# Two attention and feed-forward layers: the first item prepared half by half, the last half's biases put ahead of its input and its last products split in two

**Profile.** The page is one execution under the profiler, slowest core; times in us unless marked ns, Lnnn a source line. Parts: engine busy times, 40 slices in busy tenths (PEclk is TensorE's granted clock), DMA queues, the critical chain, the costliest instruction groups (busy, mean ns, idle before and its releaser), DMA issues.

```text
span 279.5 us, 6708 instructions; the slowest of 8 cores (277.9 to 279.5 us)
## 1 busy us (share of the span) xinstructions
PE 250.3 (90%) x2378; PEld 126.5 (45%) x2378; DVE 222.9 (80%) x474; ACT 175.9 (63%) x367; POOL 136.0 (49%) x280
## 2 busy tenths in 40 slices
PE   7776989978998999998999999989889999999984
PEld 2432434433444555544553554435344454445553
DVE  3887999989988999897539999998978998871242
ACT  1121067687776878689951377977777777788511
POOL 6110464994691477446831974363705144129252
DMA  5474623346204000033850022524102000000000
GB/s 111 103 215 118 170 107 103 109 108 181 77 1 136 1 4 5 1 96 93 234 152 2 1 59 78 144 67 115 45 1 77 4 4 20 5 4 11 13 20 19
DMA packets 32311, 19.65 MB, mean 70 GB/s; under 512 B 1747, under 2 KB 31507, under 8 KB 32278
## 3 DMA queue, kind: packets, MB, share of 16 engines
q1 hardware_dynamic: 32182, 19.19, 24.8%
q10 hardware_dynamic: 96, 0.03, 0.0%
HBM read 11.28 MB, written 7.67 MB: 68 GB/s over the span
## 4 chain that ended last, share of the span: by engine, by line
PE 59%; DVE 22%; ACT 7%; issue 6%; POOL 3%; DMA 2%; SPq 0%; ACTq 0%; DVEq 0%; POOLq 0%
PE o_bank L717 16%; DVE neg_max L963 13%; PE vec_bank L687 9%; PE act_bank L698 9%; PE vec_bank L848 6%; ACT probs L864 5%; PE act_bank L839 4%; PE o_bank L742 2%; PE act_bank L799 2%; PE act_bank L663 2%; PE act_bank L838 2%; DMA x_all<-in_x 2%; DVE act_sb L1020 2%; PE vec_bank L821 2%; PE act_bank L769 1%
## 5 line engine op out<-in xcount | busy, mean ns | idle before, releaser
L963 DVE TENSOR_REDUCE neg_max<-vec_bank 128x1 f32<-128x512 f32 x256 | 160.7, 683 | 15.6 <-PE vec_bank L687 15.3
L864 ACT ACTIVATE probs<-act_bank 128x512 f32<-128x512 f32 x256 | 136.1, 600 | 40.4 <-PE act_bank L698 39.5
L687 PE MATMUL vec_bank<-qk_stack 64*128 64x512 bf16 x256 | 64.5, 380 | 8.6 <-DVE neg_max L963 5.0
L717 PE MATMUL o_bank<-probs,v_sb 128*32 128x256 f32 x1024 | 70.4, 385 | 0.3 <-ACT probs L864 0.3
L698 PE MATMUL act_bank<-qk_stack 64*128 64x256 bf16 x512 | 50.8, 273 | 3.7 <-ACT probs L864 2.7
L1164 POOL CAST max_parts<-neg_max 128x8 bf16<-128x8 f32 x32 | 6.7, 211 | 69.0 <-DVE neg_max L963 68.7
L717 PEld LDWEIGHTS o_bank<-probs,v_sb 128*32 128x32 f32 x1024 | 31.0, 109 | 17.4 <-issue 5.5
L698 PEld LDWEIGHTS act_bank<-qk_stack 64*128 64x128 bf16 x512 | 17.0, 94 | 39.5 <-issue 15.8
L687 PEld LDWEIGHTS vec_bank<-qk_stack 64*128 64x128 bf16 x256 | 17.8, 93 | 33.3 <-DVE neg_max L963 23.7
L848 PE MATMUL vec_bank<-w,act_sb 128*128 128x128 f32 x128 | 17.3, 283 | 2.4 <-issue 1.5
L839 PE MATMUL act_bank<-hT,w 128*128 128x256 f32 x64 | 18.1, 380 | 0.0
(11 more groups left out here) (100 smaller groups left out, 297.4 us busy)
## 6 DMA issues: line engine op xcount, KB each, us to landing
qk_stack<-qk_dram SPq DMA_DIRECT2D x10, 512.0 KB, 5.8
qk_dram<-parts SPq DMA_DIRECT2D x20, 192.0 KB, 2.5
qk_stack<-qk_dram SPq DMA_DIRECT2D x4, 384.0 KB, 5.0
qk_dram<-parts SPq DMA_DIRECT2D x12, 128.0 KB, 2.4
qk_dram<-parts SPq DMA_DIRECT2D x3, 288.0 KB, 3.6
rows_sb<-in_row_t SPq DMA_DIRECT2D x1, 704.0 KB
trig<-in_trig_t SPq DMA_DIRECT2D x2, 256.0 KB, 5.1
qk_stack<-qk_dram SPq DMA_DIRECT2D x2, 256.0 KB, 4.9
```

Source lines behind the costliest of these rows:

```text
L687: nc.tensor.matmul(vec_slot(("max", m, s))[:, :], q_stack[item % 2][rows, 2 * g + a, qt * P:(qt + 1) * P], k_stack[item % 2][rows, 2 * g + ...
L717: mm = nc.tensor.matmul(o_bank[32 * j:32 * j + 32, 0:HT], v_sb[item % 2][:, kc, col:col + VCOLS], probs[:, e % PBUF, s, a, :], start=kc == ...
L864: nc.scalar.activation(probs[:, u % PBUF, s].rearrange("p a n -> p (a n)"), act_bank[n % ACT_RING][:, :], ACT.Exp, scale=SCALE).then_inc(a ...
L963: nc.vector.tensor_reduce(neg_max[:, n % 2, qt, s:s + 1, a], vec_bank[place % VEC_RING][:, :], AX_X, ALU.max, negate=True).then_inc(vec_re ...
```

**Old kernel.**

| | before |
|---|---|
| median of 3 runs | 280.43 us (280.41 to 281.63) |
| profiled execution | 281.35 us; span of its slowest core 279.5 us |
| spans of the eight cores | 277.9 to 279.5 us, granted clock 1.00 on all |
| PE busy | 250.3 us (90%) |
| DVE busy | 222.9 us (80%) |
| ACT busy | 175.9 us (63%) |
| POOL busy | 136.0 us (49%) |
| chain that ended last | PE 59%, DVE 22%, ACT 7%, issue 6%, POOL 3%, DMA 2% |

**Task.**

```python
x = x + attn_a(_layernorm(x))
x = x + ffn(_layernorm(x))
x = x + attn_b(_layernorm(x))
x = x + ffn(_layernorm(x))
# attn: qkv = x @ qkv_w + qkv_b; rotary on q and k; softmax(q k^T * SCALE) @ v; @ out_w + out_b
# ffn:  h = layernorm(x) * ln_gamma + ln_beta
#       y = silu(h @ w1 + fc1_bias); return x + 0.5 * (y @ w2 + fc2_bias)
#       w1, w2 = (q - 128) * scales
```

**Modification.** At the start the jobs ln_stat, ln_in, x_t and qk of half 1 come 2.5 steps later in the order, so that half 0 goes through them first, with four more useless matmuls between. The identity and the rotary tables are loaded behind the second half of x, the tables only once it has landed. GpSimd takes the rotary sum and the subtraction of the hi part ("split_rest") of half 0, which VectorE did. At the end the four bias matmuls of the last half's first feed-forward product run ahead of that product's input, and its second product runs in two stretches, hidden chunks 0 and 1 for both row blocks, then chunks 2 and 3. Many other jobs get other places in the order; the normalization of half 6 ahead of the feed-forward goes from GpSimd to VectorE, and the row transfers of groups 24 to 27 are issued by ScalarE. The rest of the two tables is left out below.

```diff
@@ -56,11 +56,11 @@
 VEC_RING, ACT_RING, PBUF = 3, 4, 4
 DIRECT = (0, 1)
 SWAP_ON_TENSOR = ()
-ON_VECTOR = {'rope': (), 'rope_sum': (0, 1, 3, 5), 'split_rest': (0, 1), 'split_lo': (0, 1, 5), 'split_mid': (0, 1, 2, 3, 4, 5, 6, 7)}
+ON_VECTOR = {'rope': (), 'rope_sum': (1, 3, 5), 'split_rest': (1,), 'split_lo': (0, 1, 5), 'split_mid': (0, 1, 2, 3, 4, 5, 6, 7)}
 LOADS = ((2, 4), (4, 8))
 PICKED = 0
 PICKS = 2
-WARM_UP = (14, 32)
+WARM_UP = (12,26)
 WARM_STEPS = 10
 PART_DMAS = 6
 HIGH_LOADS = ((0, 2), (2, 8))
@@ -70,57 +70,60 @@
 GAP = 10
 
 MAX_T, O_T = 3.6, 2.85
-CLEAR = 3.4
-WEIGHTS = (19.0, 19.3, 22.9, 23.1, 27.5)
+CLEAR = 6.4
+WEIGHTS = (17.3, 20.0, 21.9, 23.6, 30.5)
 CONSTANTS = (0, 1)
-LAYER = 40.0
+LAYER = 32.0
 PV_T = 1.75
 V_FIRST = 3.2
 
 FIRST = ("ln_stat", "ln_in", "x_t", "qk", "swap", "rope", "rope_sum", "split_hi", "split_rest", "first_parts", "split_mid",
          "split_lo", "other_parts", "stack", "v")
 BY_ITEM = ("low_stack", "high_stack")
-ON_POOL = {'xn': (4, 6), 'hn': (0, 4, 5, 6)}
-ROWS_ON_SYNC = (0, 1, 2, 3, 4, 5, 6, 7, 8, 9, 10, 11, 12, 13, 14, 15, 16, 17, 18, 19, 24, 25, 26, 27, 28, 29, 30, 31)
+ON_POOL = {'xn': (4, 6), 'hn': (0, 4, 5)}
+ROWS_ON_SYNC = (0, 1, 2, 3, 4, 5, 6, 7, 8, 9, 10, 11, 12, 13, 14, 15, 16, 17, 18, 19, 28, 29, 30, 31)
+FC1_BIAS = 21.3
+SECOND = 2.5
+BETWEEN_FIRST = 4
 STORE = 30.45
-SPINS = ((3.2, 2), (6.2, 0), (11.0, 0), (7.8, 0), (9.4, 0), (14.7, 6))
+SPINS = ((5.2, 3), (6.0, 0), (11.5, 0), (7.8, 0), (10.4, 2), (14.5, 7))
 
 BEFORE = {
-    ('ln_stat',): (-1.7, 11.3, 19.18, 15.18, 17.08, 14.78),
-    ('ln_in',): (-0.4, 13.5, 21.5, 17.25, 19.65, 17.2),
...
+    ('ln_stat',): (-0.7, 11.3, 19.18, 14.88, 16.08, 14.38),
+    ('ln_in',): (1.6, 13.5, 21.5, 16.95, 20.15, 17.2),
...
 }
 
 BEHIND = {
...
-    ('h_t',): (11.05, 8.55, 10.45, 8.65, 10.85, 14.45, 17.58, 21.98),
...
-    ('fc2', 0): (16.75, 14.95, 15.55, 13.85, 18.45, 26.15, 29.05, 50.55),
-    ('fc2', 1): (18.46, 14.96, 15.56, 14.36, 24.36, 30.76, 29.56, 62.96),
...
+    ('h_t',): (11.15, 8.85, 11.65, 8.95, 10.95, 13.06, 16.98, 21.98),
...
+    ('fc2', 0): (16.85, 14.85, 15.25, 13.95, 18.35, 25.85, 28.35, 57.15),
+    ('fc2', 1): (18.56, 14.86, 15.26, 14.36, 26.46, 28.36, 30.36, 62.96),
 }
 
 def max_step(m):
@@ -149,11 +152,13 @@
                 if u:
                     at(n - 40, kind)
             else:
-                at(n - 40 if kind != "v" else V_FIRST + u, kind, u)
+                at(n - 40 + (SECOND if u and kind in ("ln_stat", "ln_in", "x_t", "qk") else 0) if kind != "v" else V_FIRST + u,
+                   kind, u)
         if kind == "x_t":
             at(n - 40, "pick_tables")
         if kind == "qk":
-            at(n - 40, "warm_up", 1)
+            at(n - 40 + SECOND + 0.1, "warm_up", 1)
+    at(-36.9, "spin", "before", BETWEEN_FIRST)
     at(-2, "prepare")
     at(CLEAR, "clear", 1)
     for n in CONSTANTS:
@@ -193,6 +198,7 @@
                 early = u < 4 if kind[0] not in BY_ITEM else u < 2
                 half = u - 4 if kind[0] not in BY_ITEM else 2 * u - 3
                 at(time + (0 if early else exp_step(16 * half + 15)), kind[0], u, *kind[1:])
+    at(exp_step(STEPS - 1) + FC1_BIAS, "fc1_bias", HALVES - 1)
     for kind, times in BEHIND.items():
         for u, time in enumerate(times):
             at(time + exp_step(16 * u + 15), kind[0], u, *kind[1:])
@@ -582,12 +588,13 @@
             for h in range(2):
                 rows = x[0, :, HR * D * h:HR * D * (h + 1)]
                 sp.dma_start(flat(x_half(0, h)), rows).then_inc(first_x_loaded[h], 16)
-                if h == 0:
-                    sp.dma_start(ident[:, :], ident_t).then_inc(ident_loaded, 16)
+            sp.dma_start(ident[:, :], ident_t).then_inc(ident_loaded, 16)
             sp.dma_start(w_sb[:, 0, 0:2], w_attn[0, :, 0:2]).then_inc(w_loaded, 16)
             sp.dma_start(columns[:, :], column_t).then_inc(w_loaded, 16)
             for h in range(2):
                 cols = slice(HT * h, HT * h + HT)
+                if h == 0:
+                    sp.wait_ge(first_x_loaded[1], 16)
                 sp.dma_start(trig[:, :, cols], trig_t[:, :, cols]).then_inc(tables_loaded[h], 16)
             for loaded in tables_loaded:
                 sp.wait_ge(loaded, 16)
@@ -829,15 +836,34 @@
                     if u == 0:
                         pe.wait_ge(ffn_weights, 4)
                         pe.wait_ge(bias_parts, 6)
-                    bank = act_slot(job)
+                    bank = act_bank[ACTQ[job] % ACT_RING] if u == HALVES - 1 else act_slot(job)
                     if job[2] == 0:
                         pe.wait_ge(act_read, ACT_READ["h_t", u] + 1)
                     for i in range(2):
                         c = 2 * job[2] + i
                         sums = bank[:, i * HT:(i + 1) * HT]
-                        nc.tensor.matmul(sums, fc1_bias[:, c * P:(c + 1) * P], fill[:, 1, :], start=True, stop=False)
-                        mm = nc.tensor.matmul(sums, w1[:, c * P:(c + 1) * P], hT[:, u % 2, :], start=False, stop=True)
+                        if u != HALVES - 1:
+                            nc.tensor.matmul(sums, fc1_bias[:, c * P:(c + 1) * P], fill[:, 1, :], start=True, stop=False)
+                        mm = nc.tensor.matmul(sums, w1[:, c * P:(c + 1) * P], hT[:, u % 2, :], start=False,
+                                              stop=u != HALVES - 1 or i == 1)
                     mm.then_inc(act_filled, 1)
+                elif kind == "fc1_bias":
+                    for i in range(2):
+                        bank = act_slot(("fc1", u, i))
+                        for c in range(2):
+                            nc.tensor.matmul(bank[:, c * HT:(c + 1) * HT], fc1_bias[:, (2 * i + c) * P:(2 * i + c + 1) * P],
+                                             fill[:, 1, :], start=c == 0, stop=False)
+                elif kind == "fc2" and u == HALVES - 1:
+                    if job[2] == 0:
+                        banks = [vec_slot(("fc2", u, r)) for r in range(HR)]
+                        for i, silu in enumerate(silu_done):
+                            pe.wait_ge(silu, u + 1)
+                            for r in range(HR):
+                                for c in (2 * i, 2 * i + 1):
+                                    mm = nc.tensor.matmul(banks[r][:, 0:P], act_sb[:, u % 2, c, r * P:(r + 1) * P], w2[:, c, :],
+                                                          start=c == 0, stop=c == FC - 1)
+                                if i == 1:
+                                    mm.then_inc(vec_filled, 1)
                 elif kind == "fc2":
                     r = job[2]
                     if r == 0:
```

More of the change, by code:

```diff
@@ L107 @@
-    ('high_stack', 2): (39.8, 38.77, 39.69),
+    ('ln_stat',): (-0.7, 11.3, 19.18, 14.88, 16.08, 14.38),
+    ('ln_in',): (1.6, 13.5, 21.5, 16.95, 20.15, 17.2),
+    ('x_t',): (3.5, 16.1, 23.25, 18.55, 21.25, 18.45),
+    ('qk',): (7.8, 17.6, 24.95, 20.35, 22.25, 20.95),
+    ('swap',): (9.1, 18.3, 28.15, 21.85, 25.15, 22.95),
+    ('rope',): (8.3, 18.0, 27.35, 21.75, 25.25, 20.45),
+    ('rope_sum',): (9.95, 20.05, 28.7, 22.8, 26.8, 21.6),
+    ('split_hi',): (13.4, 20.1, 29.25, 25.55, 28.95, 24.85),
@@ new lines @@
+    ('split_rest',): (14.6, 22.5, 28.95, 25.25, 27.95, 25.45),
+    ('split_mid',): (16.8, 24.0, 35.25, 25.15, 29.55, 28.05),
+    ('split_lo',): (15.5, 25.4, 36.35, 26.45, 28.35, 25.95),
+    ('v',): (10.9, 22.8, 26.95, 26.55, 26.55, 28.35),
+    ('part_out', 0): (15.0, 21.0, 34.95, 27.05, 28.35, 23.25),
+    ('part_out', 1): (16.31, 25.4, 36.26, 29.46, 32.35, 25.76),
+    ('part_out', 2): (16.61, 27.5, 36.27, 29.47, 32.36, 26.86),
+    ('low_stack',): (23.1, 23.18, 21.95),
+    ('high_stack', 0): (29.11, 35.36, 35.17),
@@ L108 @@
+    ('high_stack', 1): (29.72, 36.87, 35.18),
+    ('high_stack', 2): (38.9, 40.07, 42.49),
 }
 BEHIND = {
[L111 to L115, removed]
-    ('h_t',): (11.05, 8.55, 10.45, 8.65, 10.85, 14.45, 17.58, 21.98),
@@ L117 @@
[L117 to L120, removed]
[3 rows of a table removed]
+    ('x_biased',): (-3.4, -6.8, -15.35, -14.55, -0.65, -14.65, -29.65, -22.55),
+    ('attn_t',): (4.45, 4.85, 4.45, 3.45, 4.45, 4.85, 4.65, 5.05),
+    ('out',): (7.15, 5.65, 8.15, 4.55, 6.75, 8.65, 6.35, 11.45),
@@ new lines @@
+    ('post_stat',): (7.26, 5.86, 8.16, 5.46, 6.96, 8.86, 11.76, 11.46),
+    ('ln_post',): (9.27, 6.35, 8.47, 7.45, 9.45, 13.05, 14.17, 20.67),
+    ('h_t',): (11.15, 8.85, 11.65, 8.95, 10.95, 13.06, 16.98, 21.98),
+    ('fc1', 0): (12.45, 10.55, 12.35, 9.75, 11.65, 16.55, 18.71, 36.75),
+    ('fc1', 1): (15.25, 13.05, 12.36, 12.75, 15.05, 18.35, 18.92, 43.86),
+    ('silu', 0): (12.75, 10.95, 14.45, 10.55, 11.35, 17.05, 23.21, 41.55),
+    ('silu', 1): (16.15, 13.45, 14.46, 12.95, 15.55, 18.85, 26.22, 52.76),
[3 rows of a table added]
```

**Outcome.** New time over old: 1.0036, so close to no change.

| | before | after |
|---|---|---|
| median, 20 runs each | 280.95 us | 281.93 us |
| ratio | | 1.0036, 95% interval 1.0020 to 1.0052 |
| runs in which a core's mean granted clock was 0.994 or less | | 12 of 20 |
| median span of a core at full clock | 278.6 us | 278.5 us |
| first score maximum, step 4, last exponential, last residual sum (medians of the cores) | 21.6, 29.0, 260.5, 276.2 us | 21.4, 29.4, 261.4, 276.3 us |

The account below looks back on a forecast made before the run. The prediction took the start as bound by VectorE and the end as one chain. From 280.4 us it took 1.4 for the start and 1.5 for the end, the middle neutral: 277.5 us, range 275.9 to 279.3.

Parts of the forecast that it names:

- The middle is reordered with little net work moved: no gain or loss.: Middle: VectorE gets one 0.6 us normalization, ScalarE four transfers to issue; put at no gain or loss.
- The start gives 1.4 us.: Start: first score could start 2.5 us earlier; with stacks through DRAM and crowded transfers, 1.4 us carried into the middle.
- The bf16 parts were forecast 1.5 us earlier: Start: half 0 going first and GpSimd taking its sum and subtraction were to put the parts 1.5 us earlier.
- The idle time of 2.26 us until the second half of x landed at 6.30 us: Start: VectorE idle because both halves' statistics stand ahead of half 0's normalization; letting half 0 go first was to help.
- GpSimd's sum and subtraction run in parallel with VectorE.: Start: half 0's sum and subtraction, 1.27 and 1.16 us on GpSimd, run beside VectorE's half 1 rotary products, off the path.
- The next item's normalization behind the picks: Start: VectorE waits 1.13 us for this normalization ahead of pick copies the first scores need; moving it behind removes that.
- The other risk named: Start: rotary tables arrive at 11 us, cancelling its gain; with 2.5 us of middle waits, 281.4 us; slower given 0.05.
- The end gives 1.5 us: 0.5 from the biases, 1.0 from the second product.: End, one chain: four biases leave it, about 0.5 us; second product's first half runs during the second activation, 1.0 us.

**Why the prediction was wrong.**

The main cause of the measured loss is one line of the reordering: the row transfers of score groups 24 to 27 are issued by ScalarE and no longer by SyncE. With only this line put back the full change takes 279.99 us, a ratio of 0.9968 to the kernel before instead of 1.0036; with only this line changed, the kernel before becomes 1.0035 times as long (1.0014 to 1.0057).

**"The middle is reordered with little net work moved: no gain or loss."** This step failed and turned the sign. The four transfers were counted as issue work for ScalarE. What counted was what they had held back in SyncE's queue: the 512 KB load of the last item's q. Without them it goes out at 193 to 194 us instead of 208 us, directly behind the 128 and 384 KB of k that TensorE needs first. TensorE then waits in two places.
- On four cores k is issued near 193 us, and the score step that needs it starts 3.0 to 3.3 us later instead of 2.2 to 2.3. TensorE waits 1.1 to 1.8 us there instead of at most 0.8.
- The other four cores issue k near 191.7 us and do not wait for it, but wait 0.4 to 0.8 us at 198 us for 8 KB of row maxima. ScalarE issues these at 193.5 us with and without the line, and only with it are they late, so the delay is in the transfers and not in ScalarE's work.

These waits alone make half of the 1.9 us that the line costs the full change. In the 8 of 20 runs of the full change in which every core kept its clock the median is 281.0 us, 1.0 us more than the 279.99 us with the line put back. The other half comes with a fall of the clock. Two traces with a wait of 1.9 and 1.7 us, one of the full change with one bias sum put back and one of the kernel before with this line alone, show the granted clock at 0.50, 1.2 GHz instead of 2.4, for 3.4 us behind it. The Trainium skill, page "TensorE: Matmul & The Clock Gate", Part 1 (The HAM clock gate), says that the gate sets the clock by how busy TensorE has been; these traces agree, as the level falls behind the thin stretch and rises again in a busy one. In the full change a core was at a mean clock of 0.994 or less in 12 of 20 runs, whose median is 282.35 us, and in the change without this line in none of 11. Such a core took 280.4 us in the median, one at full clock 278.5, and the slowest of eight cores makes the time. The rest of the reordering, which includes the 0.6 us of normalization on VectorE, costs nothing that can be told: start and end in the old order gave 0.9976 (0.9957 to 0.9995), with all of the new order but this line 0.9968 (0.9954 to 0.9981).

**"The start gives 1.4 us."** This failed too. Alone it gave a ratio of 0.9990 (0.9971 to 1.0010), and a typical core lost: 279.0 us against 278.6. The bf16 parts were forecast 1.5 us earlier; they came 0.6 us earlier on the slowest core, at 18.5 us instead of 19.15, and up to 1.0 us later on the others, where they had been complete at 17.5 to 18.3. Three readings were off.
- The idle time of 2.26 us until the second half of x landed at 6.30 us was read from the slowest core, where x was late. On the other seven the statistics that need it began at 3.9 to 5.4 us, so there was less to win, and half 1 now pays: its statistics start at 6.7 us behind half 0's normalization and the picker tables, and its normalization at 8.6 us instead of 6.6 to 7.4. What the start does win is that the late core falls into line.
- "GpSimd's sum and subtraction run in parallel with VectorE." The subtraction did not beside VectorE's rotary sum of half 1: that took 1.53 us instead of 0.64, starting 0.22 us after GpSimd's subtraction and ending 0.54 us after it. With both halves on VectorE the parts were complete 0.3 us sooner, at 18.2 us, and the typical core took 278.7 us instead of 279.0. The Trainium skill, page "SBUF — State Buffer", section "Who interferes with whom", says that a VectorE tensor_tensor with both inputs in SBUF contends with GpSimd's reads, and that the port pair they share is an exclusive lock; the trace agrees (1.53 us for an operation of 0.64, most of it until GpSimd's ended).
- The next item's normalization behind the picks was booked as a gain. It brought the first score maximum 1.1 us forward in the reordering alone, but it had stood ahead of the score maxima, where VectorE also waited, and stands between them now, where VectorE has no gap; by the seventh score step 0.2 us of it were left.

The other risk named, rotary tables that come late, did not come true: their load landed in 4.2 us, and the first rotary product started at 9.78 us without a wait.

**"The end gives 1.5 us: 0.5 from the biases, 1.0 from the second product."** Alone it gave 1.0 us (ratio 0.9964, 0.9943 to 0.9985). The second product's 1.0 us came as forecast: it starts 0.15 us behind the first activation and no longer 1.18 us. The biases' 0.5 us did not come (their own terms, 0.27 and three times 0.11, add up to 0.6). They left the path behind the input, but went into TensorE's queue ahead of the transposes that this input goes through first, which then started 0.37 us after their data instead of 0.06; the first activation is complete 3.89 us after the input, where it was 3.85. With the seven useless matmuls of the full change the transposes started 0.69 us late.

Three things stay open. The first is why the k load is issued near 193 us on some cores of the full change and near 192 on others: the last writes ahead of it, issued within 0.2 us of each other, are followed by it 3.8 to 4.2 us later on the one and 2.6 to 2.7 on the other. The same two groups, 3.9 to 4.1 and 2.5 to 2.8 us, stand in the old order with the start and the end changed. The second is which load slows k. A core's own q load right behind is not enough: on the four cores that issue k first, the 128 KB land in 2.1 to 2.3 us with it, on the four others in 2.9 to 3.2 us, while loads of the first four are under way. A kernel in which SyncE holds back only the q load, with the rows on ScalarE, was not run. The third is whether matmuls in the wait would keep the clock up.

**What to carry to other kernels.**

An entry that leaves a queue also releases what stood behind it: before moving a transfer to another engine, look up the next entry of the old queue, when it will go out now, and which needed load it will share the engines with. Read waits from several cores, not from the slowest alone, since a wait that only one core has is worth little and a wait that some cores get sets the time of all. And a useful matmul placed early is free only if nothing on the critical path stands behind it.

**What the runs showed of the hardware.**

A single wait of 1.7 or 1.9 us of TensorE was followed by 3.4 us at half clock on a core (0.50 from 197.5 to 200.9 us and for as long in the other trace), and similar waits of 1.1 to 1.8 us in the profiled execution of the full change were not. So the full change took 280.8 to 281.3 us in the runs without such a fall and 281.9 to 284.2 us in those with one.

The 128 KB of k, with 384 KB issued behind them, landed 2.0 to 2.9 us after their issue on the 32 cores of four traces in which the q load came 15 to 17 us later, and 2.0 to 3.6 us on the 32 cores of four traces in which its 512 KB went out 0.9 to 1.4 us behind k. They took 2.7 us or more on 3 cores of the first 32 and on 10 of the second.

With these 512 KB under way, 8 KB of row maxima that ScalarE issued at 193.5 us were awaited until 197.9 to 198.2 us on four cores; with the 512 KB issued at 208 us, the scores that need the 8 KB ran at 197.1 us on these cores without a wait.
